# Node tensor product on TensorE: weights held stationary, transposed outer product streaming

**Profiler page.** One profiled execution on the slowest core, in us unless ns is written; L12 is line 12 of the kernel. 1 busy time (PEld: TensorE's weight loads), 2 busy tenths in 40 slices (PEclk: granted clock), 3 DMA queues, 4 the chain that ended last, 5 costly groups with the idle time before them and its releaser, 6 DMA issues. The chain is left out here.

```text
span 12234.7 us, 206103 instructions
## 1 busy us (share of the span) xinstructions
PE 10266.2 (84%) x46345; PEld 7814.7 (64%) x46345; DVE 8788.8 (72%) x27986; ACT 4336.5 (35%) x15405; POOL 8161.5 (67%) x7207
## 2 busy tenths in 40 slices
PE   6588888888888888888799999988889999999655
PEld 2277777777777777777678777777644444444333
DVE  0666666666666666666688888899769999999433
ACT  2100000000000000000266666677447777777311
POOL 0078888888888888888776566677447777777211
PEclk9965556666655655665676666677679999999655
DMA  5455555555555555555411111111257878888611
GB/s 169 146 110 111 111 111 112 111 112 111 111 111 111 110 110 110 110 111 110 90 30 29 28 28 29 29 32 32 53 154 216 217 217 215 216 217 200 93 53 51
DMA packets 985743, 1353.96 MB, mean 111 GB/s; under 512 B 278722, under 2 KB 803720, under 8 KB 985582
## 3 DMA queue, kind: packets, MB, share of 16 engines
q0 software_dynamic: 535008, 964.86, 39.7%
q1 hardware_dynamic: 402489, 357.41, 9.1%
q10 hardware_dynamic: 48212, 31.31, 0.9%
HBM read 865.67 MB, written 487.33 MB: 111 GB/s over the span
## 5 line engine op out<-in xcount | busy, mean ns | idle before, releaser
L1026 PE MATMUL weight<-shared 128*128 128x64 f32 (+2 forms) x16640 | 3744.8, 402 | 943.4 <-issue 700.4
L1026 PEld LDWEIGHTS weight<-shared 128*128 128x128 f32 x16640 | 3438.7, 297 | 1216.9 <-issue 1061.3
L474 POOL DMA_INDIRECT acc<-shared,sidx x1664 | 2757.7, 1657 | 518.8 <-issue 462.4
L522 POOL DMA_INDIRECT rectab<-shared x1666 | 1795.3, 1078 | 905.0 <-issue 861.0
L1261 ACT ACTIVATE shared<-weight 128x160 f32<-128x160 f32 x1664 | 506.1, 304 | 5091.5 <-PE weight L1026 5091.5
L549 POOL DMA_INDIRECT arena<-ftab,zz x1856 | 1766.8, 952 | 673.5 <-issue 550.4
L464 POOL DMA_INDIRECT arena<-prodtab,gidx x1664 | 1647.0, 990 | 681.2 <-issue 455.5
L1408 ACT ACTIVATE arena<-arena,zz 128x96 f32<-128x96 f32 x5568 | 1656.3, 363 | 580.9 <-DMA arena<-ftab,zz 568.3
L767 DVE SCALAR_TENSOR_TENSOR shared<-arena,shc 128x160 f32<-128x160 f32 x1664 | 642.9, 386 | 1629.6 <-DMA arena<-prodtab,gidx 1629.6
L1026 PE MATMUL bank<-WU,zzT 128*125 128x64 f32 x8000 | 1437.4, 343 | 259.1 <-ACT zzT L1261 257.3
L1026 PE MATMUL bank<-arena,zs 128*128 128x449 f32 x3712 | 1612.1, 557 | 17.5 <-DVE arena L952 17.4
(11 more groups left out here) (190 smaller groups left out, 14066.8 us busy)
## 6 DMA issues: line engine op xcount, KB each, us to landing
acctab<-zs SPq DMA_DIRECT2D x928, 224.5 KB
acc<-zeros SPq DMA_DIRECT2D x200, 156.2 KB
shared<-acc SPq DMA_DIRECT2D x400, 78.1 KB
arena<-ftab,zz POOLq DMA_INDIRECT x1856
rectab<-shared POOLq DMA_INDIRECT x1666
arena<-prodtab,gidx POOLq DMA_INDIRECT x1664, 3.5
acc<-shared,sidx POOLq DMA_INDIRECT x1664, 3.5
prodtab<-nout POOLq DMA_DIRECT2D x50, 531.2 KB, 6.5
```

What stands on the lines that cost most here:

```text
L474: pool.indirect_dma_start(acc[j % n], bass.IndirectOffsetOnAxis(ap=sidx[:, j:j + 1].bitcast(u32), axis=0), sums[:, j, 0:width], None, comp ...
L522: pool.indirect_dma_start(rectab, bass.IndirectOffsetOnAxis(ap=rows_i[:, b, t:t + 1].bitcast(u32), axis=0), recs[:, b, t, :], None).then_i ...
L1026: return nc.tensor.matmul(o, a, c, start=start, stop=stop)
```

**Starting point.**

| | value |
|---|---|
| timed runs, median (lowest, highest) | 12299.91 us (12248.68, 12341.3) |
| profiled execution | 12237.25 us, span 12234.7 us |
| mean granted TensorE clock | 0.709 |
| TensorE busy, whole span | 10266.2 us (84%) |
| VectorE / ScalarE / GpSimd busy | 8788.8 / 4336.5 / 8161.5 us |
| contraction matmuls `bank<-WU,zzT` 128x64 | x8000, 1437.4 us busy, 343 ns of one |
| their weight loads 128x125 | x8000, 1377.5 us busy, 262 ns of one |
| transposes `bank<-ident,zs` 125x125 | x3200, 641.2 us busy, 345 ns of one |

**Task.**

```python
out0 = (einsum('eu,ev,uvw->ew', x0, a0, wu000)                  # 64 x 64 products -> 64
        + INV_SQRT3 * einsum('euk,evk,uvw->ew', x1, a1, wu110)  # 32 x 32 products -> 64
        ) / sqrt(fan0)
u0 = out0 + x0 @ lu0 / sqrt(64)
u1 = out1 + einsum('euk,uv->evk', x1, lu1) / sqrt(32)
x = layernorm(2 * x + merge(u0, u1))
```

**Patch.** The contraction's operands change sides: the 128x64 block of weights is loaded, the 128x125 block of `zzT` streams, and the sums come out as 64 outputs by 125 nodes, in other columns of the same bank. ScalarE copies them to a new tile `scalarT`, and TensorE transposes them back, while it works on the next tile, after that tile's second group of transposes. The second linear term moves there too, and so does ScalarE's copy to `linear`.

```diff
+        scalarT = sb("scalarT", [S0, NP])
...
             def contract_group(n, g):
...
-                    last = mm(bank[6][0:NP, 0:S0], zzT[:, g % 4, NP * c:NP * (c + 1)], weights,
+                    last = mm(bank[6][0:S0, 256:256 + NP], weights, zzT[:, g % 4, NP * c:NP * (c + 1)],
                               start=g == 0 and c == 0, stop=False)
...
+                    if g == 1 and not (isinstance(n, int) and n == 0):
+                        node_major(n - 1, 1 - b)
                     if g > 0:
                         contract_group(n, g - 1)
-                mm(bank[6][0:NP, 0:S0], x0T, LU0[:, :], start=False)
-                mm(bank[6][0:NP, S0:D], x1T, LU1[:, :]).then_inc(c_R, 1)
+                mm(bank[6][0:S0, 256:256 + NP], LU0[:, :], x0T, start=False).then_inc(c_S, 1)
+
+            def node_major(n, b):
+                pe.wait_ge(c_Ss, n + 1)
+                plain(nc.tensor)
+                nc.tensor.transpose(bank[6][0:NP, 0:S0], scalarT[:, :], ident[0:S0, 0:S0])
+                mm(bank[6][0:NP, S0:D], xT[0:96, b, NP:2 * NP], LU1[:, :]).then_inc(c_R, 1)
...
+            node_major(NT - 1, 1)
...
                     copy(zzT[:, g % 4, :], bank[4 + g % 2][:, 0:4 * NP]).then_inc(c_zTs, 1)
+                    if g == 0 and not (isinstance(n, int) and n == 0):
+                        linear_out(n - 1)
...
+                act.wait_ge(c_S, n + 1)
+                wait(act, c_R, n)
+                copy(scalarT[:, :], bank[6][0:S0, 256:256 + NP]).then_inc(c_Ss, 1)
+
+            def linear_out(n):
                 act.wait_ge(c_R, n + 1)
-                wait(act, c_v, 4 * (n - 1) + 1)
+                if not (isinstance(n, int) and n == 0):
+                    act.wait_ge(c_v, 4 * (n - 1) + 1)
                 copy(linear[:, :], bank[6][0:NP, 0:D]).then_inc(c_Rs, 1)
...
+            linear_out(NT - 1)
```

More of the change, by code:

```diff
@@ L235, in program @@
                                                                  sems("c_st", 2))
-        c_ga, c_gd, c_M, c_zz, c_zzs, c_Rs = sem("c_ga"), sem("c_gd"), sem("c_M"), sem("c_zz"), sem("c_zzs"), sem("c_Rs")
+        c_S, c_Ss, c_ga, c_gd, c_M, c_zz, c_zzs, c_Rs = sem("c_S"), sem("c_Ss"), sem("c_ga"), sem("c_gd"), sem("c_M"), sem("c_zz"), sem("c_zzs"), sem("c_Rs")
         c_at, c_scat, c_recA, c_recD = sems("c_at", 2), sems("c_scat", 2), sem("c_recA"), sem("c_recD")
@@ L1149, in tensor_product @@
                 pe.wait_ge(c_Ts, n + 1)
-                x0T, x1T = xT[0:S0, b, 0:NP], xT[0:96, b, NP:2 * NP]
+                x0T = xT[0:S0, b, 0:NP]
                 for half in range(2):
```

**Estimate beforehand.** The prediction took TensorE, at a low granted clock, to bound the node stage down to some 24 us a tile, then VectorE. About 75 tiles saving 2.5 us each, 190 us off 12300, gave 12110 us, range 11960 to 12580.

**Effect.** The edit saved 2.6% of the run time.

The changed kernel takes 11989.86 us (median of 4 runs, 11971.55 to 11999.24) against 12308.99 us for the kernel before (4 runs, 12248.68 to 12341.3): ratio 0.9744, 95% interval 0.9704 to 0.9784. The profiled execution has a span of 11991.0 us, 243.7 us less than before. Nearly the whole difference between the two profiles lies in the node stage. The first and the last tile's sum `y<-xc,linear` stand 2670.5 us apart before (6085.5 to 8756.0) and 2429.3 us after (6079.3 to 8508.6): 26.97 and 24.54 us a tile over 99 tiles, 241.2 us in all.

What follows compares the result with a forecast made beforehand.

Steps and rivals of the forecast that it cites:

- TensorE ended a tile before the change: Node stage, 100 tiles: TensorE ends last, busy 463 of 500 us at clock 0.63, 28.3 us a tile.
- Longer streams raise the clock: Node stage: turning load time into streaming was to raise TensorE's granted clock from near 0.63 to about 0.85.
- The clock follows the streams, not the busy time: The stage with 449-column streams holds clock 1.00 while as busy as the node stage, near 0.63 with 64-column streams.
- What a pass costs: Contraction, 80 passes a tile: net +26 ns a pass at full clock, 2.1 us a tile; +52 ns at half, 4.2 us.
- The hand-over is small and hidden: Node tile: the added transpose, copy and later hand-over cost under 0.5 us and are mostly hidden.
- VectorE takes over near 24 us: Node stage: TensorE's time matters only down to some 24 us a tile, where VectorE, busy 467 of 500 us, takes over.
- The sum: Node stage: about 75 tiles save some 2.5 us each, 190 us off 12300, giving 12110 us.
- The strongest other side: Node stage: clock stays near 0.63, half-clock groups pay 0.42 us each, 3 to 4 us a tile; 0.30 chance of slower.

**Why the prediction was right.**

The forecast was faster, 12110 us with a range of 11960 to 12580; 11989.86 us was measured. The main cause is the one it named: TensorE's granted clock in the node stage rose from 0.63 to 0.97, because the contraction streams more columns for each weight load, and a tile went from 26.97 to 24.54 us. Longer streams alone give this; the later hand-over of a tile's end alone gives half of it.

- **TensorE ended a tile before the change.** Right. It was busy 463 of 500 us, and making its passes quicker by the clock alone shortened the tile.
- **Longer streams raise the clock.** Right, and shown: with the old 125-column loads and each 64-column weight block streamed twice, the clock was 0.92 and the kernel took 11984.15 us against 12229.07 us, though TensorE had strictly more to do. With each stream cut in two of 32 columns, the clock was 0.59 and the kernel took 13709.43 us. With the changed kernel's streams cut from 125 to 64 columns, the clock fell to 0.79. The size was off: 0.85 was forecast, 0.96 to 0.97 came from 6500 us on.
- **The clock follows the streams, not the busy time.** In the kernel with each stream cut in two TensorE was busy 496 of 500 us at 0.59; in the second layer's edge stage, with 449-column streams, it is busy 499 of 500 us at 1.00. By the Trainium skill, page "TensorE: Matmul & The Clock Gate", section "What's actually happening", the throttled state is the default and a busy TensorE is released from it. The trace agrees as far as the edge stage goes; it does not in the kernel with halved streams, busy 496 of 500 us at 0.59, and there the measurement decides. Whether the length of a stream or the share of TensorE's time spent streaming is what counts, no run tells apart.
- **What a pass costs.** It was put at +26 ns at full clock and +52 ns at half, from 0.85 ns for each further streamed column and half of that back for the smaller load. Averaged over a group of eight passes, it is +22 ns a pass at full clock (0.103 to 0.125 us) and +37 ns at half (0.197 to 0.234 us). That the first figure is so near is luck, for the load and the stream do not add up. In a row at full clock, passes start 0.109 us apart with 125 columns loaded and 64 or 128 streamed, 0.108 with 64 loaded and 125 streamed (the changed kernel), and 0.058 with 64 loaded and 64 streamed; with 125 loaded and 32 streamed at half clock it is 0.210, as with 64. In all of these a pass takes as long as the longer of its load and its stream, and the change, which swaps 125 and 64, leaves it as it was. What it does add is 0.33 us a group, 3.3 us a tile at full clock, at the switches between the contraction, which loads 64 columns, and the transposes, which load 128; the prediction had 2.1 us a tile in the passes and no term for the switches. Why a switch costs that is open. By the Trainium skill, page "TensorE: Matmul & The Clock Gate", section "LDWEIGHTS (loading the stationary operand)", a load takes its number of columns divided by 1.2 in ns; for 125 columns that is an estimate of 104 ns, which is near the 0.109 us of a pass at full clock, while at half clock the pass took 0.210 us, and there the measurement decides.
- **The hand-over is small and hidden.** This step failed. The hand-over (the second linear term and ScalarE's copy of the finished tile, done while the next tile is under way), moved alone with the old contraction, took the kernel from 12256.42 to 12133.19 us (ratio 0.9903, interval 0.9878 to 0.9928), 1.23 us a tile: between 6200 and 8400 us ScalarE's waits fell from 765 to 679 us in all, and the clock went to 0.74. In the changed kernel it adds nothing on top, since the longer streams alone reach the same 24.5 us.
- **VectorE takes over near 24 us.** This step failed too, though its number was close. The prediction had VectorE end the tile once TensorE no longer did. With VectorE's work cut by 3.3 us a tile the changed kernel still took 24.10 us a tile. With 13 of GpSimd's 17 record scatters it took 23.75, and with both cuts 22.06. The floor is GpSimd, which issues 17 scatters one after another, 0.96 us and a gap of 0.30 us for most of them and 3.9 us for about one in a tile: from 6200 to 8400 us of the changed kernel it issued 1513 of them without a pause, 24.7 us for each 17. The row that showed it had been read: from 8000 to 8500 us of the kernel before, GpSimd was busy 386 of 500 us with 334 instructions, and 334 gaps of 0.30 us make 100 us more. VectorE's 93% looked fuller than GpSimd's 77%, but with these gaps GpSimd's is 97%.
- **The sum.** 75 tiles at 2.5 us, 190 us, were forecast; 99 tiles at 2.44 us, 241 us, is what the two profiles show, and the medians differ by 319 us, as the kernel before was slower in most runs than in the profiled one. The 2.44 us is a mean over all tiles: the first 67 took 27.9 us each before and 24.6 after, the last 32 took 24.9 and 24.3, so some 67 tiles gained 3.3 us and the others 0.6. The term that was mis-sized is the gain of such a tile, 2.5 us in the forecast, and not their number.

The strongest other side, a clock that stays near 0.63 and a kernel near 12620 us, did not come about.

**What to carry to other kernels.**

Where TensorE is nearly always busy and its granted clock is low, look at how its time divides between weight loads and streams: here the same contraction ran at 0.63 with 64 columns for each full load, at 0.92 with 128, and at 0.59 with 32, and doubling the streamed columns at no use to the result made the kernel 2% faster. Before naming the next bound after a change, add to each engine's busy time the short fixed gaps between its instructions; GpSimd, 79% busy in the changed kernel with no gap longer than its usual 0.3 us, was full. Do not add a pass's load and its stream: here a pass cost the longer of the two, so that swapping a 125-column load with a 64-column stream cost nothing in the pass and 0.33 us a group at the switches to other matmuls.

**What the runs showed that was not expected.**

The changed kernel still falls to half clock now and then, and the trace shows what TensorE did before one such fall: ScalarE stood 2.96 us for the scatters, so TensorE had nothing for 2.36 us, and its next groups ran at half clock for about 7 us. ScalarE's line, and then TensorE's:

```profile
7213.67 0.43 ACT L1270 ACTIVATE shared<-shared 128x272 f32<-128x272 f32 x1 [2.96 <-DMA rectab<-shared]
```
```profile
7214.78 1.07 PE L1027 MATMUL bank<-zzT,WU 128*64 128x125 f32 x8 [2.36 <-ACT zzT L1270]
7215.78 0.92 PE L1134 MATMUL bank<-ident,zs 125*128 125x125 f32 x4
7217.15 1.93 PE L1027 MATMUL bank<-zzT,WU 128*64 128x125 f32 x8 [0.46 <-ACT zzT L1270]
...
7220.04 1.93 PE L1027 MATMUL bank<-zzT,WU 128*64 128x125 f32 x8
```

With 13 scatters those long waits are gone, and the clock is 1.00 in every stretch from 6500 to 8000 us. A wait that a slow neighbour causes thus costs TensorE twice, once for the wait and once for the clock. The length of the streams shows here as well: of the 37 falls from 6500 to 8400 us of the changed kernel, 35 came after a gap of TensorE longer than 0.87 us, mostly 2.2 us, while in the kernel before, with 64 columns streamed, 70 of 76 came with no gap as long as that.

The four transposes after a contraction group cost 0.58 us from start to start at full clock with 64 columns loaded by the contraction, whether it streams 125 or 64, and 0.43 us with 125 loaded. Only the steps next to the switch are longer (0.16 and 0.20 us instead of 0.11); why they are, no run here tells.

The long scatters of GpSimd are not a fixed share: from 6500 to 8000 us, 61 of 1032 took over 3 us in the changed kernel, 17 of 901 in the kernel before, and none of 819 with four scatters a tile left out. What makes them long is open.
